# Second layer's scores: one-hots of the targets stored and loaded again, kinds' one-hots on ScalarE, all relation adds on VectorE, 14 slots

## The chip, the cores and the metric

The kernel runs on one core of one Trainium2 chip. Its time is the device time of one launch in microseconds (us): the median of three runs before the change is 5804.67 us (5801.96 to 5810.58). A profile of one execution stands beside it.

## The reference

The program is a graph network of four layers on 3125 nodes of 256 features and 53125 edges. An edge has a source, a target (`dst`), a kind out of 64 and a weight, and the edges are sorted by target. Each layer adds a message passing part, a token mixing part and a mixture of experts to x. The change touches two places of it.

In the first layer, each edge carries a row of h, weighted, and a target sums its edges' rows:

```python
h = x @ W.T + b
msg = edge_val[:, None] * h[edge_col]
agg = jax.ops.segment_sum(msg, edge_row, num_segments=N)
```

In the second layer, an edge has one score for each of four heads, from its target's query, its source's key and a row for its kind:

```python
rel = rel_w[edge_relations]
mod_k = K[src] + 0.2 * rel[:, None, :]
scores = jnp.einsum('ehd,ehd->eh', Q[dst], mod_k) / D ** 0.5
```

A softmax over each target's edges and a weighted sum of V[src] follow it. The second layer's mixing (a linear attention with four memory rows, `MemoryMix`) is independent of the scores and runs in the same stage.

## The kernel before

The edges are laid out in 440 steps (`STEPS`) of 128 edges (`W`), padded so that all targets of a step lie in one tile of 125 nodes (`P`, 25 tiles); eight steps are a group (`GROUP`), 55 groups in all. Two rows of bf16 numbers in HBM, written once by an early stage, hold for each edge slot the target's place in its tile (`local_rows`, -1 for padding) and the kind (`kind_rows`).

A row of the target's tile is brought to its edges by a matmul with a one-hot matrix: 125 places by 128 edges, one where the place is the edge's target. Such a matrix is made for a whole group: `local_rows` of the group is loaded to all 125 partitions (each partition gets the same 1024 numbers), and VectorE compares them with the partition's number.

The first use is in the first layer's stage `mix0`, where the class `Messages` (L2170) makes messages beside the layer's mixing. SP loads a group (`load`, L2189) into the one buffer `local_in`, once the compare of the group before is done (`near_set`). VectorE compares (`compare`, L2244) into one of two buffers `near`, which waits until TensorE has used that buffer up (`expanded`), and runs one group ahead of the steps (`follow`). TensorE makes three matmuls a step (`expand`), ScalarE weighs the result, and GpSimd scatters it to HBM with an indirect DMA. SP's queue in this stage holds the weights' loads and then only these loads.

The second use is `edge_scores` (L3302), called for the second layer. Its engines work side by side, each through its own list, coupled by semaphores:

- GpSimd (L3388 and on) gathers, for each step, 128 rows of the table `keyval` (512 numbers each: key and value of the source) with an indirect DMA into one of 12 slots of `rows`. It waits until the slot's scores are made (`scored`) and its values are stored (`stashed`). After every second step it comes to `shift_pair` (L3379) for a pair of steps three pairs back: for odd pairs it adds the relation's row, lent by ScalarE, to the keys.
- SP (L3333 and on) loads the group's `local_rows` and `kind_rows` to all partitions into two buffers each (`mark`), two groups ahead, and stores the values' half of each gathered row to HBM (`kept`) in the order of the steps. A store waits for its gather, so what stands behind it waits too.
- TensorE (L3406 and on) makes, for each step, three matmuls that bring the target's query to the edges (L3418) and two that bring the kind's row (L3421 and L3422), into one of three pairs of PSUM banks; a pair's banks are free once VectorE has multiplied (`multiplied`). After each pair comes a turn of the second mixing (`mix.pe_turn`).
- ScalarE copies the kind's rows of odd pairs out of PSUM into `lent` (L3366), for GpSimd, which cannot read PSUM here, and does the mixing's turns.
- VectorE goes through turns of a pair each: every fourth turn two compares for the next group, `near` (L3432) and `which` (L3433); on even pairs the relation's add (L3454); the multiply of the pair before with its query (L3462); the reduce over each head of the pair before that (L3466), and the mixing's turn (`mix.dve_turn`). The mixing's work is uneven: after a few turns, its lengths; from turn 82 on, five rounds of 24 turns with some long instructions in a row.

Of the kernel before, what the change touches and what calls it, by code (L numbers as in the profile page):

```python
# [7 lines left out]
BF16 = mybir.dt.bfloat16  # L8
# [7 lines left out]
D = 256  # L16
# [176 lines left out]
class Core:  # L193


    def __init__(self, nc, a, stack):
# [30 lines left out]
        self.kind_rows = nc.dram_tensor("kind_rows", (STEPS * W,), BF16, kind="Internal").ap()  # L227
        self.key_rows = nc.dram_tensor("key_rows", (STEPS * W,), F32, kind="Internal").ap()
# [1941 lines left out]
class Messages:  # L2170
# [9 lines left out]
    def place(self, ph, banks):  # L2180
        sb, sem = ph.sb, ph.sem
        self.rows = sb("rows", [W, self.SLOTS, MESSAGE])
        self.local_in, self.near = sb("local_in", [P, GROUP * W], BF16), sb("near", [P, self.NEAR, GROUP * W], BF16)
        self.halves = [bank[:, j * D:(j + 1) * D] for bank in banks for j in range(2)]
        self.cleared, self.expanded, self.weighed, self.tagged, self.near_set = (sem(n) for n in ("cleared", "expanded", "weighed", "tagged", "near_set"))
        self.marked = sem("marked")
# [24 lines left out]
    def expand(self, pe, s):  # L2211
# [9 lines left out]
        for i in range(3):  # L2221
            ins = nc.tensor.matmul(self.halves[s % len(self.halves)], self.near[:, g % self.NEAR, k * W:(k + 1) * W],  # L2222
                                   core.far_parts[:, i, bass.ds(tile, 1), :].rearrange("p o d -> p (o d)"), start=i == 0, stop=i == 2)
# [15 lines left out]
    def begin(self, v):  # L2239
        self.core.nc.vector.memset(self.rows[:, :, D + TAG:MESSAGE], 0.0).then_inc(self.cleared, 1)  # L2240
        for g in range(self.NEAR - 1):
            self.compare(v, g)

    def compare(self, v, g):  # L2244
# [4 lines left out]
        nc.vector.tensor_scalar(self.near[:, g % self.NEAR, :], self.local_in[:], core.row[0:P, 0:1], None, ALU.is_equal).then_inc(self.near_set, 1)  # L2249
# [6 lines left out]
def mix0(core):  # L2256
# [4 lines left out]
    with Phase(nc, "m0") as ph:  # L2261
# [42 lines left out]
        def _(sp):  # L2304
# [16 lines left out]
            for g in range(1, GROUPS):  # L2321
                messages.load(sp, g)
            sp.wait_ge(core.emptied, 32)
            sp.wait_ge(messages.marked, 16 * GROUPS)
# [977 lines left out]
def edge_scores(core, name, table, kept, query, relation, factor, scores, heads):  # L3302
# [7 lines left out]
    SLOTS, PAIR_BANKS = 12, 3  # L3310
# [3 lines left out]
    with Phase(nc, name) as ph:  # L3314
        rows = ph.sb("rows", [W, SLOTS, 2 * D])
        local_in, kind_in = ph.sb("local_in", [P, 2, GROUP * W], BF16), ph.sb("kind_in", [128, 2, GROUP * W], BF16)
        near, which = ph.sb("near", [P, 2, GROUP * W], BF16), ph.sb("which", [128, 2, GROUP * W], BF16)
        number, rel, relparts = ph.sb("number", [128, 1]), ph.sb("rel", [128, dim]), ph.sb("relparts", [128, PARTS, dim], BF16)
# [3 lines left out]
        marked = [ph.sem(f"marked{k}") for k in range(2)]  # L3322
        const, scaled, near_set, which_set, chain_sem = (ph.sem(n) for n in ("const", "scaled", "near_set", "which_set", "chain"))
        expanded, shifted, multiplied, scored = (ph.sem(n) for n in ("expanded", "shifted", "multiplied", "scored"))
        banks = [ph.ps_pair(f"pair{k}") for k in range(PAIR_BANKS)]
        LENT, BEHIND = 2, 3
        lent = ph.sb("lent", [W, LENT, 2, dim])
        lent_set, lent_added = ph.sem("lent_set"), ph.sem("lent_added")
# [4 lines left out]
        def _(sp):  # L3333
# [13 lines left out]
            mark(0)  # L3347
            mark(1)
# [10 lines left out]
        def _(act):  # L3359
            for turn in range(PAIRS):  # L3360
                if turn % 2:
                    n = turn // 2
                    act.wait_ge(expanded, 2 * (turn + 1))
                    if n >= LENT:
                        act.wait_ge(lent_added, n - LENT + 1)
                    nc.scalar.activation(lent[:, n % LENT], banks[turn % PAIR_BANKS][:, :, D:D + dim], ACT.Copy).then_inc(lent_set, 1)  # L3366
# [12 lines left out]
        def shift_pair(pool, pair):  # L3379
            if pair % 2 == 0:  # L3380
                return
            n = pair // 2
            for s in (2 * pair, 2 * pair + 1):
                pool.wait_ge(gathered[s % SLOTS], 16 * (s // SLOTS + 1))
            pool.wait_ge(lent_set, n + 1)
            nc.gpsimd.tensor_tensor(heads_of(keys(pair)), heads_of(keys(pair)), over_heads(lent[:, n % LENT]), ALU.add).then_inc(lent_added, 1)

        @block.gpsimd  # L3388
        def _(pool):
            for s in range(STEPS):  # L3390
# [5 lines left out]
                if s % 2 and s // 2 >= BEHIND:  # L3396
                    shift_pair(pool, s // 2 - BEHIND)
            for pair in range(PAIRS - BEHIND, PAIRS):
                shift_pair(pool, pair)

        @block.tensor
        def _(pe):
# [3 lines left out]
            for s in range(STEPS):  # L3406
                g, k = s // GROUP, s % GROUP
                if k == 0:
                    pe.wait_ge(near_set, g + 1)
# [7 lines left out]
                for i in range(PARTS):  # L3417
                    nc.tensor.matmul(banks[pair % PAIR_BANKS][:, s % 2, 0:D], near[:, g % 2, k * W:(k + 1) * W],  # L3418
                                     query[:, i, bass.ds(tile, 1), :].rearrange("p o d -> p (o d)"), start=i == 0, stop=i == PARTS - 1)
                there = banks[pair % PAIR_BANKS][:, s % 2, D:D + dim]  # L3420
                nc.tensor.matmul(there, which[:, g % 2, k * W:(k + 1) * W], stacked[:], start=True, stop=False)  # L3421
                nc.tensor.matmul(there, which[0:64, g % 2, k * W:(k + 1) * W], relparts[0:64, 2, :], start=False, stop=True).then_inc(expanded, 1)  # L3422
# [4 lines left out]
        def _(v):  # L3427
            def compare(g):
                v.wait_ge(marked[g % 2], 32 * (g // 2 + 1))
                if g >= 2:  # L3430
                    v.wait_ge(expanded, GROUP * (g - 1))
                nc.vector.tensor_scalar(near[:, g % 2, :], local_in[:, g % 2, :], core.row[0:P, 0:1], None, ALU.is_equal).then_inc(near_set, 1)  # L3432
                nc.vector.tensor_scalar(which[:, g % 2, :], kind_in[:, g % 2, :], number[:, 0:1], None, ALU.is_equal).then_inc(which_set, 1)  # L3433

            v.wait_ge(const, 64)
            link = Chain(v, chain_sem).link
# [9 lines left out]
            compare(0)  # L3446
            for turn in range(PAIRS + 2):
                if turn % (GROUP // 2) == 0 and turn * 2 // GROUP + 1 < GROUPS:
                    compare(turn * 2 // GROUP + 1)
                if turn < PAIRS and turn % 2 == 0:  # L3450
# [4 lines left out]
                if 1 <= turn < PAIRS + 1:  # L3455
                    pair = turn - 1
                    if pair % 2:
                        v.wait_ge(expanded, 2 * (pair + 1))
                        v.wait_ge(lent_added, pair // 2 + 1)
                    else:  # L3460
                        v.wait_ge(shifted, pair // 2 + 1)
# [1078 lines left out]
```

## Time and profile before

| | us |
|---|---|
| median of three runs | 5804.67 (5801.96 to 5810.58) |
| the profiled execution | 5808.1 |
| its span, first to last instruction | 5806.3 |

| engine | busy us of the span | share |
|---|---|---|
| TensorE | 4330.2 | 75% |
| VectorE | 3110.7 | 54% |
| GpSimd | 2756.5 | 47% |
| ScalarE | 1576.9 | 27% |

The scores' stage is one of many. Its gathers (L3395, 440 of them) are busy 441.5 us, its three query matmuls a step 323.7 us. The shares above are means over all stages, so they tell little about one; the rows below cut the stage out. In rows, PE is TensorE's matmul, PEld its weight load, DVE is VectorE, ACT ScalarE, POOL GpSimd, SP the engine that issues most DMAs; "g_sc" names the tiles of `edge_scores` (g1_sc in the code), "m_" those of `mix0`.

### The profile page before, as it was taken

The page shows a single profiled execution, that of the slowest core. Times are in us where ns is not written, and L with a number is a line of the kernel's source. Part 1 is how long each engine was busy: PE and PEld are TensorE (multiplying, and loading weights), DVE is VectorE, ACT ScalarE, POOL GpSimd, SP SyncE. Part 2 cuts the span into 40 slices and gives each one's busy share as a digit, 9 for nine tenths or more (in the row PEclk, how much of TensorE's full clock was granted, in tenths as well). Part 3 has the DMA queues.
Part 4 walks back from the last instruction along what each step waited for, and adds up shares of the span by engine and source line. Part 5 has one row for each costly group of instructions (what it writes and reads, how often), then busy time and mean ns, then how long its engine had stood idle before and what let it go on. Part 6 is the DMA issues. An engine that isn't in the chain of part 4 may idle for free. (4 is left out here: it accounts for less than half of the span.)

```text
span 5806.3 us, 72247 instructions
## 1 busy us (share of the span) xinstructions
PE 4330.2 (75%) x19209; PEld 3173.3 (55%) x19209; DVE 3110.7 (54%) x7469; ACT 1576.9 (27%) x3813; POOL 2756.5 (47%) x2774
## 2 busy tenths in 40 slices
PE   2688876878976777739859668787499987777674
PEld 1346665656853544424548546666277664566463
DVE  5414444751046677769861457888422233677742
ACT  1234443543230101111333211000233333333221
POOL 1456665521206887838735367665000016566434
PEclk9788998988986765569969879888699988888877
DMA  6222234850127988847432244443100013222334
GB/s 187 89 100 102 105 106 144 254 158 15 36 77 235 294 280 273 278 134 239 127 103 73 93 117 111 108 111 81 46 0 0 0 51 87 78 86 87 73 103 122
DMA packets 455422, 691.41 MB, mean 119 GB/s; under 512 B 69554, under 2 KB 339384, under 8 KB 454673
## 3 DMA queue, kind: packets, MB, share of 16 engines
q0 software_dynamic: 115216, 335.54, 19.5%
q1 hardware_dynamic: 318883, 330.30, 18.4%
q10 hardware_dynamic: 20978, 21.42, 1.2%
q8 instruction: 162, 2.65, 0.2%
q14 instruction: 183, 1.50, 0.1%
HBM read 496.82 MB, written 191.05 MB: 118 GB/s over the span
## 5 line engine op out<-in xcount | busy, mean ns | idle before, releaser
L829 POOL DMA_INDIRECT m_rows<-support,edge x440 | 448.2, 1019 | 993.2 <-POOLq L129 745.6
L4021 POOL DMA_INDIRECT g_sp_rows<-h,src_at x440 | 468.6, 1065 | 214.7 <-issue 113.3
L2203 POOL DMA_INDIRECT messages<-m_rows,place_at x440 | 430.0, 977 | 295.1 <-ACT m_rows L2237 178.0
L3395 POOL DMA_INDIRECT g_sc_rows<-keyval,src_at x440 | 441.5, 1003 | 247.2 <-issue 107.9
L3418 PE MATMUL g_sc_pair<-g1q_parts,g_sc_near 125*128 x1320 | 323.7, 374 | 177.7 <-DVE g_sc_rows L3462 133.2
L4070 PE MATMUL g_sp_bank<-g_sp_rows,g_sp_same 128*125 128x264 f32 x880 | 305.4, 454 | 85.3 <-DVE g_total L4210 36.6
L850 PE MATMUL m_half<-m_rows,m_marks 128*125 128x256 f32 x880 | 255.6, 425 | 111.4 <-issue 69.0
L888 DVE TENSOR_TENSOR g_total<-g_total,m_half 125x256 f32 x440 | 184.6, 419 | 243.9 <-PE m_half L850 114.2
L1390 DVE SCALAR_TENSOR_TENSOR x<-f_y,f_comb,x 125x256 f32 x200 | 96.7, 484 | 381.0 <-PE f_y L1207 381.0
L3646 POOL TENSOR_TENSOR g_sp_rows<-g_sp_rows,g_alpha 128x512 f32<-128x512 f32 x220 | 225.8, 1044 | 116.3 <-DMA g_sp_rows<-kept 113.4
L3657 PE MATMUL g_sp_bank<-g_sp_rows,g_sp_same 128*125 128x260 f32 x880 | 263.0, 420 | 17.1 <-DVE g_sp_same L3664 10.7
L1249 ACT ACTIVATE f_hid<-f_h,f_shift,f_scale 128x375 f32<-128x375 f32 (+1 forms) x320 | 195.8, 612 | 291.5 <-PE f_h L1186 285.4
L3418 PEld LDWEIGHTS g_sc_pair<-g1q_parts,g_sc_near 125*128 125x128 bf16 x1320 | 134.2, 116 | 240.7 <-issue 200.7
L850 PEld LDWEIGHTS m_half<-m_rows,m_marks 128*125 128x125 f32 x880 | 164.9, 207 | 179.9 <-issue 113.3
L2222 PE MATMUL m_message<-far_parts,m_near 125*128 x1320 | 195.3, 289 | 87.1 <-ACT m_rows L2237 74.7
L2237 ACT ACTIVATE m_rows<-m_message,edge 128x256 f32<-128x256 f32 x440 | 182.7, 478 | 276.3 <-DMA bias_rows<-g_front_bias_parts 143.5
L4070 PEld LDWEIGHTS g_sp_bank<-g_sp_rows,g_sp_same 128*125 128x125 f32 x880 | 164.5, 214 | 142.1 <-issue 76.1
L954 PE MATMUL g_sums_bank<-g_sums_rows,g_sums_marks 128*125 128x256 f32 x880 | 203.4, 387 | 50.8 <-ACT g_sums_marks L945 50.5
L2222 PEld LDWEIGHTS m_message<-far_parts,m_near 125*128 125x128 bf16 x1320 | 133.6, 101 | 147.9 <-issue 111.1
L3657 PEld LDWEIGHTS g_sp_bank<-g_sp_rows,g_sp_same 128*125 128x125 f32 x880 | 132.0, 187 | 148.0 <-issue 107.7
L954 PEld LDWEIGHTS g_sums_bank<-g_sums_rows,g_sums_marks 128*125 128x125 f32 x880 | 162.5, 189 | 91.5 <-ACT g_sums_marks L945 68.8
L972 DVE TENSOR_TENSOR g_total<-g_total,g_sums_bank 125x256 f32 x440 | 185.1, 421 | 50.4 <-PE g_sums_bank L954 37.7
(732 smaller groups left out, 10637.1 us busy)
## 6 DMA issues: line engine op xcount, KB each, us to landing
g_sums_rows<-messages SPq DMA_DIRECT2D x110, 520.0 KB
kept<-g_sc_rows SPq DMA_DIRECT2D x440, 128.0 KB
g_sp_rows<-kept SPq DMA_DIRECT2D x440, 128.0 KB
answer_rows<-zero ACTq DMA_DIRECT2D x1, 14592.0 KB
g_sc_kind_in<-kind_rows SPq DMA_DIRECT2D x55, 256.0 KB
m_local_in<-local_rows SPq DMA_DIRECT2D x55, 250.0 KB
g_sc_local_in<-local_rows SPq DMA_DIRECT2D x55, 250.0 KB
g_sp_local_in<-local_rows SPq DMA_DIRECT2D x55, 250.0 KB
```

Source lines behind the costliest of these rows:

```text
L829: nc.gpsimd.indirect_dma_start(self.rows[:, k, :], None, self.table, bass.IndirectOffsetOnAxis(ap=core.far_at[:, s:s + 1], axis=0)).then_i ...
L850: nc.tensor.matmul(self.halves[s % slots], self.mark(s), self.rows[:, s % self.SLOTS, :], start=True, stop=True).then_inc(self.summed, 1)
L954: nc.tensor.matmul(halves[s % len(halves)], marks[:, s // GROUP % HELD, s % GROUP, :], rows[:, s % SLOTS, 0:D], start=True, stop=True).the ...
L1249: nc.scalar.activation(hid[layer][:, i % 2, mo, 0:n], hbank[q % HR][:, 0:n], func, scale=scale[layer][:, g, mo:mo + 1], bias=shift[layer][ ...
L2203: nc.gpsimd.indirect_dma_start(core.messages, bass.IndirectOffsetOnAxis(ap=core.place_at[:, s:s + 1], axis=0), self.rows[:, k, :], None).t ...
L2222: ins = nc.tensor.matmul(self.halves[s % len(self.halves)], self.near[:, g % self.NEAR, k * W:(k + 1) * W], core.far_parts[:, i, bass.ds(t ...
L3395: nc.gpsimd.indirect_dma_start(rows[:, k, :], None, table, bass.IndirectOffsetOnAxis(ap=core.src_at[:, s:s + 1], axis=0)).then_inc(gathere ...
L3418: nc.tensor.matmul(banks[pair % PAIR_BANKS][:, s % 2, 0:D], near[:, g % 2, k * W:(k + 1) * W], query[:, i, bass.ds(tile, 1), :].rearrange( ...
L3646: nc.gpsimd.tensor_tensor(mine, mine, alpha[:, 2 * pair:2 * pair + 2, :].unsqueeze(3).to_broadcast([W, 2, heads, dim]), ALU.mult).then_inc ...
L3657: nc.tensor.matmul(banks[s % BANKS][0:P, 0:D + heads], same[:, s % RING, :], rows[:, s % SLOTS, :], start=True, stop=True).then_inc(summed, 1)
L4021: nc.gpsimd.indirect_dma_start(self.rows[:, k, :], None, self.table, bass.IndirectOffsetOnAxis(ap=core.src_at[:, s:s + 1], axis=0)).then_i ...
L4070: nc.tensor.matmul(self.banks[s % self.BANKS][0:P, 0:D + self.heads], self.same[:, g % 2, k, :], self.rows[:, s % self.SLOTS, :], start=Tr ...
```

## The change

In `mix0`, the compared group gets one partition more (126 instead of 125; the number of the last is made -1, so it marks padding) and is stored to HBM as `near_rows`, group by group, by SP. The compare of a buffer now also waits for the store of what was in it. In `edge_scores` the group's `near` is loaded from `near_rows` (125 partitions) instead of being compared; the kinds are loaded straight into `which` and turned into one-hots in place by two instructions of ScalarE, (kind - number) squared and then the positive part of 1 minus that. Both have three buffers (`HELD`), and their loads are issued in the middle of a group, behind the store of its fourth step, and wait for TensorE alone. GpSimd makes no adds, ScalarE lends nothing, and VectorE makes the relation's add for every pair. The gathered rows have 14 slots.

```diff
@@ place, load, store of Messages
-        self.local_in, self.near = sb("local_in", [P, GROUP * W], BF16), sb("near", [P, self.NEAR, GROUP * W], BF16)
+        self.local_in, self.near = sb("local_in", [P + 1, GROUP * W], BF16), sb("near", [P + 1, self.NEAR, GROUP * W], BF16)
...
-        sp.dma_start(self.local_in[:], core.local_rows[mine].partition_broadcast(P)).then_inc(self.marked, 16)
+        sp.dma_start(self.local_in[:], core.local_rows[mine].partition_broadcast(P + 1)).then_inc(self.marked, 16)
+
+    def store(self, sp, g):
+        sp.wait_ge(self.near_set, g + 1)
+        sp.dma_start(self.core.near_rows[g], self.near[:, g % self.NEAR, :]).then_inc(self.stored[g % self.NEAR], 16)
...
@@ begin, compare of Messages
+        nc.vector.tensor_scalar(self.spare[:], core.row[0:P + 1, 0:1], float(P), -float(P + 1), ALU.is_equal, ALU.mult).then_inc(self.numbered, 1)
+        v.wait_ge(self.numbered, 1)
+        nc.vector.tensor_tensor(self.number[:], core.row[0:P + 1, 0:1], self.spare[:], ALU.add).then_inc(self.numbered, 1)
+        v.wait_ge(self.numbered, 2)
...
+            v.wait_ge(self.stored[g % self.NEAR], 16 * (g // self.NEAR))
-        nc.vector.tensor_scalar(self.near[:, g % self.NEAR, :], self.local_in[:], core.row[0:P, 0:1], None, ALU.is_equal).then_inc(self.near_set, 1)
+        nc.vector.tensor_scalar(self.near[:, g % self.NEAR, :], self.local_in[:], self.number[:, 0:1], None, ALU.is_equal).then_inc(self.near_set, 1)
@@ mix0, SP
             for g in range(1, GROUPS):
                 messages.load(sp, g)
+                messages.store(sp, g - 1)
+            messages.store(sp, GROUPS - 1)
@@ edge_scores
-    SLOTS, PAIR_BANKS = 12, 3
+    SLOTS, PAIR_BANKS, HELD = 14, 3, 3
...
             def mark(g):
-                if g >= 2:
-                    sp.wait_ge(which_set, g - 1)
-                    sp.wait_ge(near_set, g - 1)
+                if g >= HELD:
+                    sp.wait_ge(expanded, GROUP * (g - HELD + 1))
                 mine = slice(g * GROUP * W, (g + 1) * GROUP * W)
-                sp.dma_start(local_in[:, g % 2, :], core.local_rows[mine].partition_broadcast(P)).then_inc(marked[g % 2], 16)
-                sp.dma_start(kind_in[:, g % 2, :], core.kind_rows[mine].partition_broadcast(128)).then_inc(marked[g % 2], 16)
...
+                sp.dma_start(which[:, g % HELD, :], core.kind_rows[mine].partition_broadcast(128)).then_inc(kind_in[g % HELD], 16)
+                sp.dma_start(near[:, g % HELD, :], core.near_rows[g, 0:P, :]).then_inc(near_in[g % HELD], 16)
...
-                if s % GROUP == 0 and s // GROUP + 2 < GROUPS:
+                if s % GROUP == GROUP // 2 and HELD <= s // GROUP + 2 < GROUPS:
                     mark(s // GROUP + 2)
@@ edge_scores, ScalarE
+            def kinds(g):
+                mine = which[:, g % HELD, :]
+                act.wait_ge(kind_in[g % HELD], 16 * (g // HELD + 1))
+                nc.scalar.activation(mine, mine, ACT.Square, bias=minus[:, 0:1]).then_inc(apart, 1)
+                act.wait_ge(apart, g + 1)
+                nc.scalar.activation(mine, mine, ACT.Relu, scale=-1.0, bias=one[:, 0:1]).then_inc(which_set, 1)
...
             for turn in range(PAIRS):
-                if turn % 2:
...
-                    nc.scalar.activation(lent[:, n % LENT], banks[turn % PAIR_BANKS][:, :, D:D + dim], ACT.Copy).then_inc(lent_set, 1)
+                if turn % (GROUP // 2) == 1 and 2 * turn // GROUP + 1 < GROUPS:
+                    kinds(2 * turn // GROUP + 1)
                 mix.act_turn(act, turn)
@@ edge_scores, GpSimd
-                if s % 2 and s // 2 >= BEHIND:
-                    shift_pair(pool, s // 2 - BEHIND)
@@ edge_scores, TensorE
                 if k == 0:
-                    pe.wait_ge(near_set, g + 1)
+                    pe.wait_ge(near_in[g % HELD], 16 * (g // HELD + 1))
                     pe.wait_ge(which_set, g + 1)
@@ edge_scores, VectorE
-                if turn % (GROUP // 2) == 0 and turn * 2 // GROUP + 1 < GROUPS:
-                    compare(turn * 2 // GROUP + 1)
-                if turn < PAIRS and turn % 2 == 0:
+                if turn < PAIRS:
...
-                        v.wait_ge(lent_added, pair // 2 + 1)
...
+                    v.wait_ge(shifted, pair + 1)
```

## Rows read from the trace of the kernel before

**Rows 1.** Windows, scores' stage: busy us (instructions) by engine, clock, DMA share, GB/s.

```profile
1754.00:1776.00 22.00, 0.14 (x1) 0.13 (x2) 2.83 (x13) 0.00 (x0) 9.49 (x10) 0.50 0.68 202
1776.00:1810.00 34.00, 19.98 (x100) 10.86 (x99) 29.98 (x35) 1.50 (x6) 22.54 (x18) 0.50 0.75 219
1810.00:2050.00 240.00, 183.99 (x1028) 125.45 (x1028) 162.35 (x298) 25.19 (x90) 194.13 (x190) 0.73 0.91 287
2050.00:2490.00 440.00, 310.75 (x1533) 187.56 (x1533) 329.65 (x537) 46.67 (x135) 353.24 (x330) 0.59 0.88 273
2490.00:2503.00 13.00, 3.95 (x20) 2.18 (x20) 7.35 (x12) 0.28 (x1) 5.21 (x5) 0.50 0.77 177
```

**Rows 2.** Order of time on GpSimd: start us, duration, instruction, idle time before.

```profile
2005.21 0.96 POOL L3395 DMA_INDIRECT g_sc_rows<-keyval,src_at  x1 [0.16 <-issue]
2006.47 0.95 POOL L3395 DMA_INDIRECT g_sc_rows<-keyval,src_at  x1 [0.30 <-issue]
...
2009.93 1.28 POOL L3386 TENSOR_TENSOR g_sc_rows<-g_sc_rows,g_sc_lent 128x512 f32<-128x512 f32 x1
2011.37 0.97 POOL L3395 DMA_INDIRECT g_sc_rows<-keyval,src_at  x1 [0.16 <-issue]
```

**Rows 3.** Waits of GpSimd, 1810 to 2490 us: us in total, times, longest.

```profile
POOL g_sc_rows L3395 <- issue: 102.4, 370, 2.0
POOL g_sc_rows L3395 <- DVE g1b_scores L3466: 23.3, 28, 2.9
POOL g_sc_rows L3395 <- DMA g_sc_rows<-keyval,src_at: 1.2, 4, 0.3
```

**Rows 4.** Groups of instructions, 1740 to 2510 us: busy us, mean ns, idle before.

```profile
L3386 POOL TENSOR_TENSOR g_sc_rows<-g_sc_rows,g_sc_lent 128x512 f32<-128x512 f32 x110 | 143.2, 1301 | 22.9 <-ACT g_sc_lent L3366 14.6 <-DMA g_sc_rows<-keyval,src_at 5.4 <-issue 1.1
L3454 DVE TENSOR_TENSOR g_sc_rows<-g_sc_rows,g_sc_pair 128x512 f32<-128x512 f32 x110 | 75.1, 683 | 110.5 <-DMA g_sc_rows<-keyval,src_at 43.5 <-PE g_sc_pair L3422 33.0 <-issue 29.9
L3432 DVE TENSOR_SCALAR g_sc_near<-g_sc_local_in,row 125x1024 bf16<-125x1024 bf16 x55 | 43.0, 783 | 15.1 <-DMA g_sc_kind_in<-kind_rows 14.8 <-issue 0.2
L3433 DVE TENSOR_SCALAR g_sc_which<-g_sc_kind_in,g_sc_number 128x1024 bf16<-128x1024 bf16 x55 | 33.8, 615 | 0.0
```

**Rows 5.** Order of time on VectorE at the stage's end.

```profile
2497.91 0.68 DVE L3462 TENSOR_TENSOR g_sc_rows<-g_sc_rows,g_sc_pair 128x512 f32<-128x512 f32 x1
2498.51 0.68 DVE L3466 TENSOR_REDUCE g1b_scores<-g_sc_rows 128x8 f32<-128x512 f32 x1
2501.20 0.69 DVE L3462 TENSOR_TENSOR g_sc_rows<-g_sc_rows,g_sc_pair 128x512 f32<-128x512 f32 x1 [2.01 <-POOL g_sc_rows L3386]
```

**Rows 6.** Order of time at the stage's start, SP's queue and VectorE.

```profile
1758.82 0.53 SPq L3345 DMA_DIRECT2D g_sc_kind_in<-kind_rows  x1
...
1774.71 0.48 DVE L3432 TENSOR_SCALAR g_sc_near<-g_sc_local_in,row 125x1024 bf16<-125x1024 bf16 x1 [13.26 <-DMA g_sc_kind_in<-kind_rows]
1775.11 0.48 DVE L3433 TENSOR_SCALAR g_sc_which<-g_sc_kind_in,g_sc_number 128x1024 bf16<-128x1024 bf16 x1
```

**Rows 7.** Groups on ScalarE in the first layer's sums, 960 to 1210 us.

```profile
L945 ACT ACTIVATE g_sums_marks<-g_sums_marks,g_sums_one 128x1000 f32<-128x1000 f32 x55 | 62.1, 1128 | 1.8
L943 ACT ACTIVATE g_sums_marks<-g_sums_marks 128x1000 f32<-128x1000 f32 x55 | 57.0, 1037 | 128.7 <-POOL g_sums_marks L931 128.7
```

**Rows 8.** Waits of VectorE and TensorE, 1754 to 2503 us.

```profile
DVE g_sc_rows L3454 <- DMA g_sc_rows<-keyval,src_at: 43.5, 17, 4.2
...
DVE g_sc_near L3432 <- DMA g_sc_kind_in<-kind_rows: 14.8, 2, 13.3
...
PE g_sc_mbank L3100 <- ACT g_sc_mkvrow L3175: 9.2, 5, 2.2
```

**Rows 9.** Windows, first layer's mixing, columns as in rows 1.

```profile
260.00:600.00 340.00, 279.05 (x1261) 186.21 (x1260) 107.94 (x255) 145.54 (x396) 201.70 (x208) 0.86 0.29 102
```

**Rows 10.** Tile m_local_in: who waited for it, us, times.

```profile
  DVE m_near L2249: 16.7, 2
```

**Rows 11.** Windows, columns as in rows 1: highest share in 30 us, and the start.

```profile
2080.00:2110.00 30.00, 22.97 (x120) 13.98 (x118) 18.52 (x34) 3.66 (x14) 24.03 (x24) 0.73 0.95 286
...
1760.00:1768.00 8.00, 0.00 (x0) 0.00 (x0) 1.16 (x8) 0.00 (x0) 4.74 (x5) 0.50 0.99 294
```

More of the change, by code:

```diff
@@ L2322, in _ @@
                 messages.load(sp, g)
+                messages.store(sp, g - 1)
+            messages.store(sp, GROUPS - 1)
             sp.wait_ge(core.emptied, 32)
+            for k in range(messages.NEAR):
+                sp.wait_ge(messages.stored[k], 16 * len(range(k, GROUPS, messages.NEAR)))
             sp.wait_ge(messages.marked, 16 * GROUPS)
@@ L3315, in edge_scores @@
         rows = ph.sb("rows", [W, SLOTS, 2 * D])
-        local_in, kind_in = ph.sb("local_in", [P, 2, GROUP * W], BF16), ph.sb("kind_in", [128, 2, GROUP * W], BF16)
-        near, which = ph.sb("near", [P, 2, GROUP * W], BF16), ph.sb("which", [128, 2, GROUP * W], BF16)
-        number, rel, relparts = ph.sb("number", [128, 1]), ph.sb("rel", [128, dim]), ph.sb("relparts", [128, PARTS, dim], BF16)
+        near, which = ph.sb("near", [P, HELD, GROUP * W], BF16), ph.sb("which", [128, HELD, GROUP * W], BF16)
+        number, minus, one = ph.sb("number", [128, 1]), ph.sb("minus", [128, 1]), ph.sb("one", [128, 1])
+        rel, relparts = ph.sb("rel", [128, dim]), ph.sb("relparts", [128, PARTS, dim], BF16)
         stacked = ph.sb("stacked", [128, dim], BF16)
@@ L3321, in edge_scores @@
         stashed = [ph.sem(f"stashed{k}") for k in range(SLOTS)]
[L3322 to L3323 removed]
+        near_in, kind_in = [ph.sem(f"near_in{k}") for k in range(HELD)], [ph.sem(f"kind_in{k}") for k in range(HELD)]
+        const, scaled, numbered, apart, which_set, chain_sem = (ph.sem(n) for n in ("const", "scaled", "numbered", "apart", "which_set", "chain"))
         expanded, shifted, multiplied, scored = (ph.sem(n) for n in ("expanded", "shifted", "multiplied", "scored"))
         banks = [ph.ps_pair(f"pair{k}") for k in range(PAIR_BANKS)]
[L3326 to L3328 removed]
         mix = MemoryMix(core, ph)
@@ L3417, in _ @@
                 for i in range(PARTS):
-                    nc.tensor.matmul(banks[pair % PAIR_BANKS][:, s % 2, 0:D], near[:, g % 2, k * W:(k + 1) * W],
+                    nc.tensor.matmul(banks[pair % PAIR_BANKS][:, s % 2, 0:D], near[:, g % HELD, k * W:(k + 1) * W],
                                      query[:, i, bass.ds(tile, 1), :].rearrange("p o d -> p (o d)"), start=i == 0, stop=i == PARTS - 1)
                 there = banks[pair % PAIR_BANKS][:, s % 2, D:D + dim]
-                nc.tensor.matmul(there, which[:, g % 2, k * W:(k + 1) * W], stacked[:], start=True, stop=False)
-                nc.tensor.matmul(there, which[0:64, g % 2, k * W:(k + 1) * W], relparts[0:64, 2, :], start=False, stop=True).then_inc(expanded, 1)
+                nc.tensor.matmul(there, which[:, g % HELD, k * W:(k + 1) * W], stacked[:], start=True, stop=False)
+                nc.tensor.matmul(there, which[0:64, g % HELD, k * W:(k + 1) * W], relparts[0:64, 2, :], start=False, stop=True).then_inc(expanded, 1)
                 if s % 2:
@@ L3427, in _ @@
         def _(v):
[L3428 to L3433, printed above, removed]
+            nc.vector.memset(one[:], 1.0).then_inc(numbered, 1)
             v.wait_ge(const, 64)
+            nc.vector.tensor_scalar(minus[:], number[:], -1.0, None, ALU.mult).then_inc(numbered, 1)
             link = Chain(v, chain_sem).link
```

35 lines of the change are left out of this document (11 added, 24 removed).

## The prediction

> **What bounds the kernel now.** I read the span and its stages first, then the second layer's scores stage stretch by stretch, then GpSimd's order of time in it, then who waits for whom, and last the DMA view. The stage runs from about 1754 us, where GpSimd issues the first gather, to 2503 us, where the last reduce ends: 749 us in five stretches [rows 1]. The first 22 us are a start in which nothing computes, the next 34 us a ramp in which VectorE is busy 29.98 us, then come two long stretches of 240 and 440 us, and 13 us of tail. In the long ones the reader is to see that GpSimd and the DMA engines are full together: GpSimd 194.13 of 240 us and 353.24 of 440 us, DMA shares 0.91 and 0.88. VectorE (162 and 330 us) and TensorE (184 and 311 us, at granted clocks of 0.73 and 0.59, moving between its two levels, 1.2 and 2.4 GHz) have room.
>
> GpSimd's busy time understates it. In order of time [rows 2] it does four gathers and one relation add and starts over: from the gather after one add (2005.21) to the one after the next (2011.37) is 6.16 us, made of gathers 1.25 us apart (0.95 busy, 0.30 of issue that nothing releases) and an add of 1.28 us. 110 such turns are 678 us of the 727 us after 1776. The waits agree [rows 3]: between 1810 and 2490 us gathers wait 102.4 us for issue, 23.3 us for a score reduce to free a slot, and 1.2 us for a gather's landing. So GpSimd sets the pace.
>
> **The change part by part.**
>
> *Adds leave GpSimd.* 110 adds, 143.2 us of it [rows 4], go. What is left on GpSimd is 1.25 us a step: 440 x 1.25 = 550 us instead of 678. The copies for them on ScalarE go too, beside ScalarE's 74 busy us in 749 [rows 1] worth nothing.
>
> *Adds enter VectorE, compares leave it.* 110 adds of 683 ns are 75.1 us; 55 + 55 compares of 783 and 615 ns are 43.0 + 33.8 = 76.8 us [rows 4]. By durations that is -2 us. By starts it is more: back to back these instructions start 0.60 us apart (2497.91, 2498.51 [rows 5]), and a compare pair, the second begun before the first ends, took 0.88 us (1774.71 to 1775.59 [rows 6]): 66 against 48 us, +18 us. I take the dearer end: six tenths of it, 11 us, fall into the 440 us stretch and make VectorE's 330 us there 341, still under what the DMA needs below, so it costs nothing on the path; without that cover it would cost the 18 us.
>
> *Kinds' one-hots on ScalarE.* 55 x (Square + Relu). The same two on 128 x 1000 elements took 1037 and 1128 ns in the first layer's sums [rows 7]; for 1024 that is 2.2 us a group, 122 us in all, hidden as busy time beside the 74. As a chain it is 2.2 us behind the kinds' landing, ahead of the group's matmuls. The load of group g+2 is issued behind the kept store of step 8g+3, and the adds of that group come 14 steps later, 19 to 21 us. In the crowded start a landing took 15.9 us (issued 1758.82, used 1774.71 [rows 6]); with 2.2 us and two steps of TensorE, about 2 us, that is 20. So it costs nothing if a landing is anything shorter, as later it is: compares waited for these loads 14.8 us in all [rows 8], 13.26 of it at the start [rows 6]. Queued behind ScalarE's new wait are the second mix's copies and exponentials, and TensorE's mix matmuls wait for those; bounds 0 and +10 us (the 9.2 us that TensorE already waits for such a copy [rows 8], doubled at the worst), I take 0.
>
> *Targets' one-hots loaded.* 125 x 1024 x 2 bytes, 250 KB, a group from the stored rows in place of a broadcast of that size: same bytes, no instruction of VectorE. Distinct rows instead of one row read 125 times may be a few us better or worse over the stage; no row shows it; -8 to +8 us, 0 taken. SP issues as many DMAs as before here, but four steps later in a group.
>
> *The store in the first pass.* 55 DMAs of 252 KB more on SP, 14 MB in a stage whose DMA share is 0.29 [rows 9]. SP has its semaphore already when it comes to them. The compare gets one more wait, for a store issued two groups earlier; so far the compares waited for their loads twice, 16.7 us, at the start [rows 10]. Bounds 0 and +4 us, 1 taken, with the three small instructions at its start.
>
> *14 slots.* Two gathers more in flight; it is what gives the DMA something to do while VectorE is in the second mix's bursts, where GpSimd waited the 23.3 us. In the start it lets 14 gathers go ahead of the first add; the ramp itself is VectorE's (29.98 of 34 us) and stays; -3 to +3 us, 0 taken.
>
> **What is late next, and the sum.** With GpSimd at 550 us the DMA engines are next. The traffic stays: 0.91 x 240 = 218.4 us and 0.88 x 440 = 387.2 us of full engines. The highest share held for 30 us is 0.95, the highest in 8 us 0.99, at the start, with 294 GB/s [rows 11]. If the shares rise to 0.96, between those two, the stretches take 227.5 and 403.3 us: 12.5 + 36.7 = 49 us less. At 0.92, just over the first of the two, it is 22 us less, at 0.99 it is 68 us less. The tail loses the 2.0 us for which the last multiply waited for GpSimd's add [rows 5]. Sum: -49 - 2 + 1 = -50 us. The profiled execution took 5808.1 us (span 5806.3), so 5758; it stands 3.5 us above the median of the timed runs, 5804.67, so 5754.7: I say 5755.
>
> **A rule that speaks against it.** In the rows, the DMA share stops at 0.95 in 30 us although GpSimd never waited for it. The Trainium skill, DMA: Bandwidth & Descriptors, section "Why a DMA increments its semaphore by 16 and not by 1", says that a transfer is split over the largest number of engines up to 16 that divides its partitions: 125 partitions go to 5. By that rule the targets' load, which stays at 125 partitions, loads five engines: per group (8 x 384 + 256)/16 + 250/5 = 258 KB on each against a mean of 224 KB, 1.15 times, and at a mean share of 0.91 those five are already full; the sum would be rival 1. No row tells engines apart.
>
> **Rivals.**
>
> 1. *The DMA is already the limit, unevenly.* Some engines are full when the mean stands at 0.91, and a freed GpSimd only queues more. For: the shares of 0.91 to 0.95, and VectorE waiting 43.5 us for gathers [rows 8]. Against: GpSimd waits 1.2 us for landings [rows 3], and its 6.16 us turn has no wait in it. Then only part of the 23.3 us at the slots comes back, say 15: 5790.
> 2. *The DMA is no limit.* Its packets get shorter when the broadcast goes, and VectorE and GpSimd decide: the long stretches hold 190 and 330 of GpSimd's instructions [rows 1], four in five of them gathers, so 152 and 264 steps; at 1.40 us, midway between 1.25 and 1.54, they take 213 and 370 us, -97: 5708. For: a slot's life ends with VectorE, and both have room. Against: 294 GB/s at a share of 0.99 [rows 11], hardly over the 287 of the long stretch at 0.91 [rows 1].
> 3. *Slower: TensorE starts its groups behind ScalarE.* If the kinds land late, each group waits for landing + 2.2 us + 2 us of matmuls, with 14 steps to hide it in. Before, a group took 8 x 1.54 = 12.3 us, so 14 steps are 21.6 us: above a landing of 17.4 us the new chain is slower than the old pace. With more gathers queued than in the start's 15.9 us it could be 19: 23.2 x 8/14 = 13.3 us a group, 55 x 0.95 = 52 us more: 5857. For: the start's landing. Against: the same loads made hardly anyone wait after the start [rows 8].
> 4. *Nothing is gained*: the adds that VectorE takes fall into its bursts, where gathers already wait 23.3 us for a reduce [rows 3], and the slots empty no faster: 5800 to 5810. For: the ramp, 29.98 of 34 us [rows 1]. Against: the long stretches, three quarters busy or less.
>
> **Chances.** Forecast (5720 to 5780) 0.62, rival 1 (5780 to 5800) 0.17, rival 2 0.08, rival 3 0.07, rival 4 0.06. A measurement of this kernel tells about 0.2%, 11.6 us, from no change. Faster by more: 0.62 + 0.08 + two thirds of rival 1 = 0.81; within: the other third and most of rival 4, 0.11; slower: 0.08. The range 5715 to 5795 leaves out most of rivals 2 to 4, two in ten. The likeliest case's own range is 5720 to 5780.
>
> **What the profile after would show.** GpSimd: gathers 1.25 us apart, no add, and waits for a slot (reduce or kept store) or none. VectorE: 220 adds of 683 ns, no compare. ScalarE: 55 Squares and Relus near 1.1 us each, TensorE waiting for them at the start alone. DMA shares of 0.94 to 0.98 in the long stretches, together about 630 us long instead of 680. The first pass within 2 us of before. It is wrong if the share stays near 0.91 while gathers wait for landings (rival 1), if it falls and VectorE is full (rivals 2 and 4), or if TensorE waits for ScalarE's Relu in every group (rival 3).

## The result, and the profile after

The changed kernel took 5842.04 us (median of 9 runs, 5834.37 to 5855.02) where the kernel before, beside it, took 5802.75 (10 runs): a ratio of 1.0067, with a 95% interval of 1.0057 to 1.0077. It is 39 us slower, where 50 us faster was forecast; a second measurement below gave 1.0065.

All of the loss lies in the second layer's scores. The stage starts 2 us earlier than before, so no cost of the store in the first pass shows here, and ends at 2539 us instead of 2503: 787 us instead of 749. Behind it the profiled execution, 5833.4 us long, is even 11 us shorter than that of before, in stages that the change doesn't touch. The stretches of [rows 1], in the changed kernel (columns as there):

```profile
1754.00:1776.00 22.00, 1.41 (x7) 0.88 (x8) 2.10 (x12) 2.29 (x2) 11.51 (x13) 0.50 0.86 260
1776.00:1810.00 34.00, 20.45 (x105) 11.14 (x102) 30.86 (x40) 9.19 (x9) 16.14 (x13) 0.50 0.68 209
1810.00:2050.00 240.00, 174.64 (x937) 118.87 (x936) 142.81 (x266) 53.57 (x86) 129.99 (x138) 0.72 0.85 260
2050.00:2490.00 440.00, 298.74 (x1507) 184.21 (x1508) 310.78 (x522) 98.59 (x133) 251.09 (x255) 0.62 0.86 266
2490.00:2540.00 50.00, 24.99 (x130) 13.68 (x127) 34.84 (x56) 3.44 (x3) 21.26 (x21) 0.53 0.78 211
```

The reader is to see that in the two long stretches every share but ScalarE's has fallen. GpSimd has room, as forecast (130 us of 240 instead of 194), but the DMA share went down from 0.91 and 0.88 to 0.85 and 0.86, and TensorE and VectorE do less in the same time than before. No engine is full. So I went to the waits of the stage, those of GpSimd, VectorE and TensorE (us in total, times, longest):

```profile
POOL g_sc_rows L3404 <- DVE g1b_scores L3459: 202.2, 75, 4.4
...
DVE g_sc_rows L3451 <- DMA f_W<-answer_rows: 121.7, 27, 6.0
DVE g_sc_rows L3451 <- PE g_sc_pair L3427: 114.0, 54, 17.2
...
PE g_sc_pair L3423 <- DVE g_sc_rows L3455: 138.9, 47, 7.6
PE g_sc_mbank L3177 <- ACT g_sc_mqT L3209: 28.6, 10, 3.8
```

The gathers now wait 202.2 us for a reduce to free a slot; before it was 27.6 us over the whole stage, 23.3 of it in the long stretches [rows 3]. VectorE's adds (L3451) wait 235.7 us for these two, 110.5 us in all before [rows 4], where there were half as many; the load that 27 of the waits are put down to belongs to another stage, so it was something else. TensorE waits 28.6 us for ScalarE, but in the second mixing (L3177); for the kinds' one-hots, rival 3's sign, no wait of TensorE is listed. All three wait for one another; which link is late is read from one such wait, in order of time. VectorE stands still for 5.61 us ahead of the add of pair 38:

```profile
1908.30 0.68 DVE L3459 TENSOR_REDUCE g1b_scores<-g_sc_rows 128x8 f32<-128x512 f32 x1
1914.59 0.69 DVE L3451 TENSOR_TENSOR g_sc_rows<-g_sc_rows,g_sc_pair 128x512 f32<-128x512 f32 x1 [5.61 <-DMA f_W<-answer_rows]
```

This add needs the gathers of steps 76 and 77 and the matmuls up to step 77. Counts say that both were done. By 1904 SyncE had issued 78 stores of gathered rows, each of which waits for its gather, and by 1909 TensorE shows the last matmul of 78 steps (the line of the stores, then that of the last matmul; engine, count, shortest, median and longest ns, first and last start):

```profile
L3367 SPq DMA_DIRECT2D kept<-g_sc_rows x78: 319/320/6304, 1764.9 to 1903.3; - x78
```

```profile
L3427 PE MATMUL g_sc_pair<-g_sc_relparts,g_sc_which x78: 199/232/233, 1775.4 to 1908.6; 64*128 64x64 bf16 x78
```

So the add starts 11 us after its second gather was stored and 5.8 us after its last matmul is shown to end. What GpSimd does in that time:

```profile
1903.04 0.94 POOL L3404 DMA_INDIRECT g_sc_rows<-keyval,src_at  x1 [3.70 <-DVE g1b_scores L3459]
1904.28 0.94 POOL L3404 DMA_INDIRECT g_sc_rows<-keyval,src_at  x1 [0.30 <-issue]
...
1910.54 0.95 POOL L3404 DMA_INDIRECT g_sc_rows<-keyval,src_at  x1 [0.30 <-issue]
1911.79 0.95 POOL L3404 DMA_INDIRECT g_sc_rows<-keyval,src_at  x1 [0.30 <-issue]
1916.74 0.95 POOL L3404 DMA_INDIRECT g_sc_rows<-keyval,src_at  x1 [4.00 <-DVE g1b_scores L3459]
```

It issues eight gathers 1.25 us apart, up to 1912.74, until the slots are out; before, an add stood after every fourth [rows 2]. VectorE goes on 1.85 us after that. TensorE stands still too, since its next pair needs VectorE's multiply of pair 37:

```profile
1910.56 0.20 PE L3427 MATMUL g_sc_pair<-g_sc_relparts,g_sc_which 64*128 64x64 bf16 x1
1916.13 0.82 PE L3423 MATMUL g_sc_pair<-g1q_parts,g_sc_near 125*128 x3 [5.38 <-DVE g_sc_rows L3455]
```

The trace also records updates of semaphores, not all of them. Of the one that TensorE raises with the last matmul of each step it has these, beside the ends that the profile shows:

```
shown ends, us   1905.92  1906.89  1907.87  1908.84  1909.82  1910.76  (next 1917.17)
updates, us      1905.94  1910.88  1914.47  1914.54  1914.60
```

Three updates within 0.13 us, where matmuls of one step take 0.97, and VectorE's add follows the first of them. Between 1810 and 2490 us the trace has 408 updates of TensorE's semaphores in the changed kernel, of which 213 come more than 0.5 us after the last shown end before them, up to 4.81 us; in the kernel before it is 67 of 316, up to 1.91 us.

The wait of pair 38 is no exception. The idle time of VectorE before its adds, from the fourth pair on, can be split into three parts: up to the shown end of the pair's last matmul, from there to the store of its second row (which shows that the row had landed), and the rest. In the changed kernel these are 39, 0 and 186 us; before, with half as many adds there, 27, 62 and 18 us. So after the change no add waits for a late row, which speaks against rival 1: nearly all of the waiting lies behind matmuls that are shown done.

### The profile page after: what moved, and what is told of

Its sections match the earlier page's. It is cut to its first block and busy times, and to the rows that moved or that the text cites. A ratio compares the mean times of both kernels' runs of the same rounds, so it can differ in the third digit from the quotient of the medians.

```text
span 5831.6 us, 71878 instructions
## 1 busy us (share of the span) xinstructions
PE 4331.6 (74%) x19209; PEld 3173.8 (54%) x19209; DVE 3097.0 (53%) x7473; ACT 1669.9 (29%) x3813; POOL 2600.2 (45%) x2664
## 5 line engine op out<-in xcount | busy, mean ns | idle before, releaser
L3404 POOL DMA_INDIRECT g_sc_rows<-keyval,src_at x440 | 431.8, 981 | 449.8 <-DVE g1b_scores L3459 202.2
L3451 DVE TENSOR_TENSOR g_sc_rows<-g_sc_rows,g_sc_pair 128x512 f32<-128x512 f32 x220 | 150.1, 682 | 245.2 <-DMA f_W<-answer_rows 121.7
```

What stands on the lines that cost most here:

```text
L3404: nc.gpsimd.indirect_dma_start(rows[:, k, :], None, table, bass.IndirectOffsetOnAxis(ap=core.src_at[:, s:s + 1], axis=0)).then_inc(gathere ...
```

## The experiments

Each ratio is to the kernel before on the same chip, with its 95% interval. At first I had two theories and a small one: A, the targets' load of 125 partitions uses few DMA engines; B, VectorE's adds in one line hold what comes behind them; C, TensorE waits for ScalarE's kinds. D, VectorE's work, and E, GpSimd's chains, came later. In the edits, add, multiply and reduce stand for VectorE's instructions with their waits, and lines that only follow from an edit (buffers, semaphores, ranges) are left out.

**The targets' load with 126 partitions.**

```diff
-near[:, g % HELD, :], core.near_rows[g, 0:P, :]   # near of P rows
+near[:, g % HELD, :], core.near_rows[g]           # near of P + 1 rows
```

> The changed kernel, but the second layer's scores load the targets' one-hots with 126 partitions instead of 125 (the stored rows have the last one, whose number no target has; TensorE still reads 125). Theory A: a transfer of 125 partitions loads few DMA engines, the gathers that lie on these land late in each group (VectorE's add waits 122 us for gathers, 27 times, always at the same steps of a group), and the ring of slots stalls. Then 126 partitions, which split over 14, bring back most of the 39 us: 5795 to 5815, or less than the kernel before if the compares and GpSimd's adds were worth something. Theory B: the loss is VectorE's order: all adds stand there in line, and what waits for a gather holds the multiply and reduce of earlier pairs. Then this run stays at 5835 to 5850. Theory C: TensorE waits for ScalarE's kinds: 5835 to 5850 too.

1.0023 (1.001 to 1.0036), against 1.0067 for the changed kernel: part of the loss.

**The odd pairs' adds back on GpSimd.**

```diff
+if s % 2 and s // 2 >= BEHIND:
+    shift_pair(pool, s // 2 - BEHIND)     # as before, with ScalarE's copy
```

> The changed kernel with the relation adds of the odd pairs back on GpSimd, from ScalarE's copy of the bank; all else as changed. Theory B (VectorE's order): the time goes back to 5795 to 5810. Theory A (few DMA engines): gathers still land late; GpSimd's time for the adds comes back on top: 5835 to 5860. Theory C: 5835 to 5860.

0.999 (0.9977 to 1.0003): all of the loss is gone, with the loads, ScalarE's kinds and the 14 slots of the change in place. So neither A nor C makes the loss by itself; the 125 partitions and ScalarE's kinds are still there.

**VectorE: add of t, reduce of t-1, multiply of t.**

```diff
 add(turn)
-multiply(turn - 1); reduce(turn - 2)
+reduce(turn - 1); multiply(turn)
```

> The changed kernel with another order on VectorE: add of pair t, reduce of pair t-1, multiply of pair t, so that the slots come back one turn earlier and nothing of pair t-1 but its reduce stands behind a late gather of pair t. Theory B: most of the loss comes back, 5790 to 5815. Theory A: the ring has a turn more of slack, so a part, 5815 to 5835. Theory C: 5835 to 5850.

1.0011 (1.0 to 1.0023): most of the loss is gone with the adds on VectorE.

**The kernel before with the 126 partitions.**

```diff
-core.local_rows[mine].partition_broadcast(P)
+core.local_rows[mine].partition_broadcast(P + 1)
```

> The kernel before, with its broadcast load of the targets' numbers in the second layer's scores written to 126 partitions instead of 125; nothing else is changed. Theory A: the same few engines held the kernel before back, so it gains 10 to 40 us: 5760 to 5793. Theory B and C: within 5 us of 5803.

1.0005 (0.9994 to 1.0015). Theory A said 10 to 40 us; the kernel before has nothing from it.

**The changed kernel again, and one part of the change alone.**

> The changed kernel again, as the yardstick beside the three others on this chip. Expected by every theory: 1.005 to 1.008 times the kernel before, its scores stage 25 to 40 us longer.

1.0065 (1.0052 to 1.0078). The part alone, on the kernel before:

```diff
-if turn < PAIRS and turn % 2 == 0:     # VectorE's add of the even pairs
+if turn < PAIRS:                       # of all pairs; GpSimd's and ScalarE's go
```

> The kernel before with one part of the change alone: the relation adds of the odd pairs go from GpSimd (and ScalarE's copy of the bank) to VectorE, in line with the others; 12 slots, compares and loads as before. Theory B (in one line on VectorE, each add's wait for its gathers holds the multiply and reduce of earlier pairs; GpSimd's time was no limit): slower than before by 0.4 to 1.2%, as with 12 slots there is less slack than with 14. Theory A (few DMA engines carry the targets' load; the adds themselves are harmless): the kernel before had that load too, so within 0.2% of before, or faster by up to 0.8% since GpSimd is freed. Theory D (VectorE simply has too much to do): slower too, but then VectorE is busy over 0.85 of the long stretches.

1.0063 (1.005 to 1.0077). This one part is the whole loss. VectorE is busy 160.82 of 240 us, 0.67, so it isn't full, and the DMA share falls as in the changed kernel:

```profile
1810.00:2050.00 240.00, 175.50 (x966) 119.44 (x964) 160.82 (x310) 14.47 (x51) 137.43 (x143) 0.71 0.87 268
```

**Mends combined.** The first and third edit together:

> The changed kernel with both mends that each took back a part: the order add of t, reduce of t-1, multiply of t on VectorE, and the targets' load of 126 partitions. If they mend two different losses (0.55% and 0.43% below the changed kernel's 1.0067), the parts add: 0.996 to 0.999 times before. If both mend one loss (a late gather that holds VectorE), the second adds little: 1.000 to 1.003.

1.0018 (1.0007 to 1.0028): they don't add, so both seem to mend one loss. The first and second together:

> The changed kernel with the odd pairs' adds on GpSimd and the targets' load of 126 partitions. Theory A and B together: the load still costs something when the adds are out of line, so 0.993 to 0.997 times before. Theory B alone: as without the 126 partitions, 0.998 to 1.000.

0.9971 (0.996 to 0.9983), faster than the kernel before and than the changed one.

**VectorE's waits kept, the odd pairs' work left out.**

```diff
 for k in (2 * turn, 2 * turn + 1): v.wait_ge(gathered[...], ...)
 v.wait_ge(expanded, 2 * (turn + 1))
-add(turn)
+if turn % 2 == 0: add(turn)
```

> The changed kernel with the relation add of the odd pairs left out, so that its scores lack the relation there; the waits of VectorE for the odd pair's gathers and matmuls stand where they stood. Theory B (the wait in line costs, not the work): the loss stays, 1.004 to 1.007 times before. Theory D (the 110 adds of VectorE's time cost, as every VectorE instruction lies on the loop from gather to slot): the loss goes, 0.996 to 1.001.

This kernel leaves out the odd pairs' relation add, so their scores lack the kind's row. 1.0044 (1.0028 to 1.006): about two thirds of the loss without the work. D explains about a third, and by the interval anything from a tenth to six tenths; GpSimd has no adds here either.

**VectorE: add of t, multiply of t, reduce of t-1.**

```diff
-reduce(turn - 1); multiply(turn)
+multiply(turn); reduce(turn - 1)
```

> The changed kernel with VectorE's turn as add of pair t, multiply of pair t, reduce of pair t-1: no multiply stands behind the wait of a later add, and each reduce but the last follows its multiply before the next add's wait. Theory B: as good as the order add, reduce, multiply (1.0011) or better, 0.998 to 1.001. Theory D: the work is the same and a bubble between add and multiply comes on top, 1.004 to 1.009.

1.0056 (1.0038 to 1.0074). Here no multiply stands behind a later wait, and yet it is hardly better than the change: B, as I had it, falls.

**12 slots**, in the changed kernel (`SLOTS = 12`).

> The changed kernel with 12 slots instead of 14. If the ring of slots (gather, landing, add, multiply, reduce, next gather) is the loop that sets the pace, a pair of slots less shortens the lead of each gather by one turn of 3.5 us: 1.010 to 1.020 times before. If TensorE's banks and VectorE's line are the loop and the slots are not, 1.006 to 1.008.

1.0077 (1.0059 to 1.0094): at most a little for a pair of slots; the ring's length doesn't set the pace.

**Every fourth pair on GpSimd**, with 126 partitions (`if pair % 4 != 3: return` in place of `pair % 2 == 0`).

> A split between the two kernels: GpSimd adds every fourth pair, VectorE the other three of four, with the targets' load of 126 partitions. GpSimd's turn falls from 6.16 us per two pairs to about 11.1 per four. Theory B: two of four pairs stand in line with no odd turn between them, so it lands between the changed kernel with 126 partitions (1.0023) and the one with all odd pairs on GpSimd (0.9971): 0.998 to 1.001. If GpSimd's pace is what the latter is bound by, and the line on VectorE costs little at three of four: 0.990 to 0.996.

1.0088 (1.0069 to 1.0107), outside both expectations. The run doesn't decide between them: GpSimd now reaches an add before ScalarE's copy for it is made, and the gathers behind it wait (GpSimd's waits, 1810 to 2450 us). In the kernel before, such waits come to 14.6 us [rows 4].

```profile
POOL g_sc_rows L3413 <- ACT g_sc_lent L3393: 99.4, 33, 7.2
```

With A to D each short of the loss, I went back to the order of time above and saw GpSimd's chains. Theory E: while GpSimd issues gathers back to back (a chain: each begins within 0.45 us of the end of the one before), VectorE learns late that TensorE is done; the adds on GpSimd had cut the chains at four. Three edits cut them otherwise.

**A pause of useless work, and a tiny one.**

```diff
 nc.gpsimd.indirect_dma_start(...)
+if s % 4 == 3:
+    twice: nc.gpsimd.memset(idle[:], 0.0)     # 128x256; the tiny one: once, 128x1
```

> The changed kernel, with two memsets of a 128x256 scratch tile on GpSimd after every fourth gather (they compute nothing that is used and wait for nothing but each other). Theory E: while GpSimd issues gathers back to back, VectorE and SyncE see TensorE's semaphore late, up to 4 us, in bursts about 1 to 2 us after the last gather of a chain of 8; GpSimd's adds had cut the chains at 4. Then any work between the gathers gives the loss back: 0.995 to 1.000 times before. Theories B and D (VectorE's line, or its work): GpSimd has room, so nothing changes, 1.005 to 1.008.

0.9993 (0.998 to 1.0005). 220 memsets that do nothing win back the 39 us, with all the adds still on VectorE and GpSimd busier. GpSimd's order of time, and the two long stretches:

```profile
1904.38 0.95 POOL L3405 DMA_INDIRECT g_sc_rows<-keyval,src_at  x1 [0.30 <-issue]
1905.33 0.69 POOL L3410 MEMSET g_sc_idle<- 128x256 f32 x2
1906.41 0.95 POOL L3405 DMA_INDIRECT g_sc_rows<-keyval,src_at  x1 [0.39 <-DVE g1b_scores L3465]
```

```profile
1810.00:2050.00 240.00, 175.88 (x1003) 120.39 (x1004) 158.12 (x295) 57.91 (x91) 164.62 (x224) 0.75 0.91 280
2050.00:2490.00 440.00, 304.52 (x1580) 185.28 (x1578) 332.13 (x551) 102.67 (x135) 304.76 (x404) 0.62 0.90 279
```

The distance over the pause is 2.03 us instead of 1.25, and the DMA share is back at 0.91 and 0.90.

> The same with one memset of 128x1 after every fourth gather: the chain is cut, but only for the shortest time. Theory E if it is the cut that counts: 0.995 to 1.000. Theory E if it is the pause's length that counts (about 1 us after four gathers, since TensorE's updates come about 1 us after the chain): 1.003 to 1.006. Theories B and D: 1.005 to 1.008.

1.007 (1.0056 to 1.0083): no gain. Its memset fits into the 0.30 us that lies between two gathers anyway, so the distance stays 1.25 us (1909.87 to 1911.12):

```profile
1909.87 0.95 POOL L3405 DMA_INDIRECT g_sc_rows<-keyval,src_at  x1 [0.30 <-issue]
1910.81 0.11 POOL L3410 MEMSET g_sc_idle<- 128x1 f32 x1
1911.12 0.95 POOL L3405 DMA_INDIRECT g_sc_rows<-keyval,src_at  x1 [0.19 <-issue]
```

It is the pause that counts, not that another instruction stands between.

**A wait instead of work.**

```diff
 pool.wait_ge(stashed[k], 16 * (s // SLOTS))
+if s % 2 == 0: pool.wait_ge(expanded, s - 6)
```

> The changed kernel in which GpSimd waits, ahead of every second gather, until TensorE is no more than 6 steps behind it; no work is added. A chain of gathers then can't go on while TensorE's updates are late. Theory E: 0.993 to 1.000. Theories B and D: the gathers get less lead (6 steps of some 10 us against 13 us), so the same or worse, 1.006 to 1.015.

0.9981 (0.997 to 0.9992), faster than the kernel before, by a wait added to an engine that has room. GpSimd's waits now, over the stage: 116.1 us for TensorE, and 41.3 us for a slot instead of 202.2.

```profile
POOL g_sc_rows L3406 <- PE g_sc_pair L3429: 116.1, 62, 13.0
...
POOL g_sc_rows L3406 <- DVE g1b_scores L3461: 41.3, 31, 5.9
```

**What is left of the other causes.** The wait with 126 partitions:

> The changed kernel with GpSimd's wait for TensorE (at most 6 steps behind) and the targets' load of 126 partitions. If the load's few DMA engines cost something of their own, 0.4% below the wait alone as it was beside the changed kernel, so 0.994 to 0.996 times before; if both only shorten the same stall, 0.997 to 0.999.

0.996 (0.9946 to 0.9974). Then with `s - 4` for `s - 6`:

> The same with at most 4 steps behind. By theory E shorter chains of gathers let TensorE's updates through sooner, 0.992 to 0.997; but a gather has then only some 6.8 us of lead where a landing takes 5 to 6.5 us, so if the lead runs out, 1.000 to 1.010.

0.9963 (0.9951 to 0.9974), no difference. In the three parts counted above, its adds wait 81 us instead of 135 behind what is shown done, but 53 us instead of 3 for rows that have yet to land. And the first with the order add, reduce, multiply:

> The first of these with VectorE's order add of pair t, reduce of t-1, multiply of t. By theory E the order only hid a part of the stall that the wait takes away, so within 0.15% of the first; if VectorE's line costs by itself, 0.2 to 0.5% below it.

0.9943 (0.9925 to 0.9961): 5745.03 us against 5781.25, the fastest kernel of the study. Its interval overlaps that of the wait with 126 partitions alone, so the order's own part is open. Its two long stretches, the second up to 2440 us, where its gathers end, hold a DMA share of 0.92 and 0.93:

```profile
1810.00:2050.00 240.00, 175.50 (x1041) 121.09 (x1040) 158.22 (x292) 55.62 (x88) 144.58 (x154) 0.78 0.92 292
2050.00:2440.00 390.00, 269.40 (x1468) 166.73 (x1467) 310.29 (x515) 98.15 (x131) 247.02 (x252) 0.66 0.93 292
```

## Why the prediction was wrong

*The step that failed* is "What is late next": with GpSimd at 550 us "the DMA engines are next", at a share of 0.96. It fell to 0.85 and 0.86. I took GpSimd's adds for a cost and nothing else, 1.28 us a turn to be saved. They were also the pause between chains of four gathers. Without them the chains grow: 39 of the changed kernel's 92 are longer than four, 20 of these of eight, where before it was one of 120. VectorE goes on with TensorE's results up to 5.8 us after their shown end, frees slots late, and GpSimd, stopped at the slots, catches up with the next long chain. The part alone gave 1.0063, two memsets in the adds' place 0.9993.

How the pause and the wait help is only in part shown. The third part of VectorE's waits, as counted above, from one profiled execution each:

| kernel | ratio | adds on VectorE | waits behind what is shown done, us | longest, us |
|---|---|---|---|---|
| before | 1 | 110 | 18 | 1.8 |
| odd pairs back on GpSimd | 0.999 | 110 | 24 | 2.2 |
| changed | 1.0067 | 220 | 186 | 5.8 |
| order add, reduce, multiply | 1.0011 | 220 | 163 | 6.7 |
| pause | 0.9993 | 220 | 140 | 4.0 |
| wait for TensorE | 0.9981 | 220 | 145 | 3.7 |

With all adds on VectorE, the edits that took the loss away left three quarters or more of this waiting. The pause and the wait made the single delays shorter; the other order left them as long, so it presumably moved them off the path. The time is therefore not the sum of the delays. Nor do the runs separate two readings of the pause, that it lets TensorE's updates through or that it holds GpSimd's pace down: the tiny memset changes neither.

*The adds on VectorE* were sized rightly as work (220 of 682 ns), and VectorE had the room. "So it costs nothing on the path" is not refuted by itself: with the odd ones' work left out about two thirds of the loss stayed, with the longer chains in place, and with the pause all 220 adds are on VectorE and the kernel is level with before.

*Kinds on ScalarE*: right in cost. They took 1.14 and 1.15 us, as the rows of [rows 7] said, and with them the kernel was level with before once the adds were back on GpSimd. TensorE's 28.6 us of waits for ScalarE in the mixing are more than the 10 us allowed for, but with the adds back on GpSimd that wait isn't listed, so it comes with the loss rather than from the kinds:

```profile
L3378 ACT ACTIVATE g_sc_which<-g_sc_which,g_sc_one 128x1024 bf16<-128x1024 bf16 x55 | 63.1, 1148 | 1.8
L3376 ACT ACTIVATE g_sc_which<-g_sc_which,g_sc_minus 128x1024 bf16<-128x1024 bf16 x55 | 62.7, 1140 | 173.6 <-DMA g_sc_which<-kind_rows 104.2 <-issue 69.4
```

*Adds leave GpSimd*: its gathers stand 1.25 us apart as said, but it then waits. *Store in the first pass*: the scores' stage starts 2.1 us earlier than before (first gather at 1751.90), where 1 us later was forecast; in the changed kernel's second run, on another chip, it starts at 1756.1, so a store's cost of a few us can't be told. *14 slots*: two slots less cost 0.1%, inside what can be told.

*The rivals.* Rival 1 had the rule of the Trainium skill, DMA: Bandwidth & Descriptors, "Why a DMA increments its semaphore by 16 and not by 1", by which, worked out, 126 partitions go over 14 engines and 125 over 5. Beside the changed kernel 126 took off 0.4%, beside the adds on GpSimd and beside the wait for TensorE 0.2% each (with intervals that overlap), and beside the kernel before nothing (1.0005). So it may be a small term that shows where GpSimd doesn't set the pace, but the DMA was no limit in the changed kernel, whose share fell. No run tells engines apart, so the rule itself is neither shown nor refuted. Rival 2, the DMA no limit, had half of it: the share did stay low, but the gathers came in chains and then none, and the kernel got slower. Rival 3 said slower, with the wrong link: no wait of TensorE for the kinds is listed, and there is no loss with the kinds in place. That its 5857 lies near the measured 5842 is luck. Rival 4 came near in "the slots empty no faster", and had no mechanism for a loss. No rival asked what GpSimd's adds did for the others.

*What stays open.* Whether the matmuls really end late in such a stretch (their ends in the profile are modelled) or only their semaphore's updates arrive late, and what in GpSimd's issue does it. DMA traffic alone doesn't: in the first layer's sums, 1000 to 1200 us of the changed kernel, the DMA share is 0.86 and GpSimd issues no DMA, and all 383 recorded updates of TensorE's semaphore come within 0.02 us of the shown end. The runs show that the loss goes away with a pause of 0.8 us in four gathers, or with a wait that keeps GpSimd close to TensorE. The share of the 126 partitions is measured, its cause isn't.

## What to carry to other kernels

Before work is taken off a busy engine, ask what its place in the order did for the others: here it broke up a stream of DMA issues, and the freed engine ran ahead and stopped. An engine that is freed may be worth holding near its consumer by a wait: here that wait took back the loss of 0.65% and 0.2% more. When the shares of the busy engines and of the DMA fall together, look in the order of time for one consumer that starts long after all its producers are shown done, and see what else was running then.

## What the runs showed of the hardware

While GpSimd issued indirect gathers 1.25 us apart, VectorE mostly went on with TensorE's results only 1 to 2 us after the chain had ended: in the changed kernel 40 of the 54 adds that started more than 0.3 us after all they needed was shown done began 0.9 to 2.1 us after a chain's end, 5.8 us after the matmul's shown end in the case above. In the kernel before it is 12 of 15, all while GpSimd is at its own add, so there the chain didn't end for a wait on VectorE. The delay isn't this stage's alone: in the first layer's mixing, 260 to 600 us, where GpSimd issues indirect scatters, 124 of 250 updates of TensorE's semaphores come over 0.5 us late in the changed kernel and 108 of 236 before. Work of 0.69 us between the fourth and the next gather, which makes their distance 2.03 us, took the loss away; 0.11 us, which leaves the distance at 1.25, did not. VectorE's own semaphores show no such delay in the trace: of the 320 recorded updates of its adds, multiplies and reduces between 1800 and 2480 us, in the changed kernel's second run, none came later than 0.02 us after the instruction's end.
